# Two diffusion blocks in fp32: conditioning weights loaded and used in two parts, constant fills moved

### Which function is being tuned?

```python
# x (16, 128, 128), cond (16, 128), context (16, 120, 128); 16 heads of 8
c_proj = silu(c) @ W_mod + b_mod                     # six vectors of 128 for each sample
shift_a, scale_a, gate_a, shift_m, scale_m, gate_m = split(c_proj, 6)
x_norm = ln(x) * (1 + scale_a) + shift_a             # the first norm: needs two of the vectors
q, k, v = split(x_norm @ W_qkv + b_qkv, 3)
x = x + gate_a * (softmax(q @ k.T * scale) @ v @ W_proj + b_proj)
x = x + cross_attention(ln(x), ln(context))
x = x + gate_m * mlp(modulate(ln(x), shift_m, scale_m))
# second block: three norms, each with gamma, beta = split(cond @ ln_w.T + ln_b), six vectors more
# self-attention with rope, cross-attention with rope, mlp
```

### What was edited?

The load of `first` becomes three DMAs: the 16 columns of `condT` ahead of x, the weights of the first two vectors behind the first stream's x, the other ten behind the second stream's x. TensorE computes two products at once and ten in a new step `mods` behind the first Q product; VectorE adds the biases in the same two parts, and the waits follow. Of the zero fill of `Kd`, VectorE does the first half at the start and GpSimd the second half at the start. GpSimd's fill of `V`, which stood first, and the fills of `Qd` and `Ks`, which stood behind the first norm's deviation, now start once the first norm is written.

```diff
 SHIFT_A, MULT_A, ... = range(12)
 NV = 12
+MODS = 2
...
     plan = [st for _, _, st in sorted(steps, key=lambda x: x[:2])]
+    rest = Step("mods")
+    rest.late = [st for st in plan if st.kind == "q" and st.f == 0][0].late
+    plan.insert([st.kind for st in plan].index("q") + 1, rest)
...
+                at, width = WCOLS["condT"]
+                sp.dma_start(first[:, at:at + width], weights[:, at:at + width]).then_inc(S["small_in"], 16)
                 load_x(0)
-                sp.dma_start(first, weights[:, 0:W_FIRST]).then_inc(S["small_in"], 16)
+                sp.dma_start(first[:, 0:MODS * D], weights[:, 0:MODS * D]).then_inc(S["mod_in0"], 16)
                 sp.dma_start(W[:, 0:W_SECOND - W_FIRST], weights[:, W_FIRST:W_SECOND]).then_inc(S["weights_in"], 16)
-                for s in range(1, STREAMS):
+                load_x(1)
+                sp.dma_start(first[:, MODS * D:at], weights[:, MODS * D:at]).then_inc(S["mod_in1"], 16)
+                for s in range(2, STREAMS):
                     load_x(s)
...
-                def modulation():
-                    dve.wait_ge(S["mod_products"], 1)
-                    for v in range(NV):
+                def modulation(part):
+                    dve.wait_ge(S["mod_products"], part + 1)
+                    for v in (range(MODS), range(MODS, NV))[part]:
                         name = f"mod{v}" if v < 6 else f"ln{v - 6}"
                         one = 1.0 if v in (MULT_A, MULT_M, MULT_1, MULT_2, MULT_3) else 0.0
-                        dve.tensor_scalar(vec[:, :, v], ps_sc[:, 0, v * B:(v + 1) * B], bcol(name), one,
+                        dve.tensor_scalar(vec[:, :, v], ps_sc[:, part, v * B:(v + 1) * B], bcol(name), one,
                                           ALU.add, ALU.add).then_inc(S["vec_ready"], 1)
                 dve.memset(ps_ao[:, :], 0.0).then_inc(S["sums_zeroed"], 1)
+                dve.memset(f32(Kd[:, 0:GH, :]), 0.0).then_inc(S["zeros_ready"], 1)
...
                         norm(x[:, st.s, :, :], P, xn, 0, st.norm_no + 1, S["xn_ready"])
                         if st.k == 0:
-                            for g in range(2):
-                                dve.memset(f32(Kd[:, g * GH:(g + 1) * GH, :]), 0.0).then_inc(S["zeros_ready"], 1)
-                                if g == 0:
-                                    modulation()
+                            modulation(0)
+                    elif st.kind == "mods":
+                        modulation(1)
...
                 fill(0, minus_half[:, :], -0.5)
-                fill(1, V[:, :, :, :, :], 1.0)
+                pool.memset(f32(Kd[:, GH:H, :]), 0.0).then_inc(S["zeros_ready"], 1)
...
                         if st.norm_no == 0:
+                            pool.wait_ge(S["xn_ready"], CB)
+                            fill(1, V[:, :, :, :, :], 1.0)
                             fill(2, f32(Qd[0:SROWS, 0, :, :, :]), 0.0)
                             fill(3, f32(Ks[SROWS:SROWS + 1, :, :, :]), 1.0)
                             fill(4, f32(Qd[0:SROWS, 1, :, :, :]), 0.0)
...
                     elif st.kind == "xT":
                         act.wait_ge(S["misc_filled"], st.use + 1)
                         if st.k == 0:
+                            act.wait_ge(S["vec_ready"], MODS)
+                        elif st.spec["mult"] not in (None, MULT_A):
                             act.wait_ge(S["vec_ready"], NV)
...
+                def modulate(part):
+                    pe.wait_ge(S[f"mod_in{part}"], 16)
+                    for v in (range(MODS), range(MODS, NV))[part]:
+                        lhs, rhs = ((w_first("mod", v), silu[:, 2, :]) if v < 6 else
+                                    (w_first("ln", v - 6), condT))
+                        last = pe.matmul(ps_sc[:, part, v * B:(v + 1) * B], lhs, rhs, start=True, stop=True)
+                    last.then_inc(S["mod_products"], 1)
                 pe.wait_ge(S["silu_done"], 1)
-                for v in range(NV):
-                    lhs, rhs = ((w_first("mod", v), silu[:, 2, :]) if v < 6 else
-                                (w_first("ln", v - 6), condT))
-                    last = pe.matmul(ps_sc[:, 0, v * B:(v + 1) * B], lhs, rhs, start=True, stop=True)
-                last.then_inc(S["mod_products"], 1)
+                modulate(0)
...
+                    elif st.kind == "mods":
+                        modulate(1)
...
                             if st.f == 0:
                                 pe.wait_ge(S["fixed_ready"], 4)
+                                pe.wait_ge(S["vec_ready"], NV)
```

More of the change, by code:

```diff
@@ L408, in block_kernel @@
                  "rest_in", "stored", "dve_chain", "fixed_ready", "sums_zeroed", "exp_done", "silu_done",
+                 "mod_in0", "mod_in1",
                  "mod_products", "vec_ready", "var_ready", "vareps_ready", "rstd_ready", "xn_ready", "cn_ready",
```

### What did one profiled run look like?

How to read it: one execution, slowest core, us unless ns; L and a number is a source line. 1 busy time by engine, 2 the same in 40 slices (tenths; PEclk the granted TensorE clock), 3 DMA queues, 4 the chain that set the end, 5 groups by cost and what they waited for, 6 DMA issues and landing times.

```text
span 497.5 us, 10420 instructions
## 1 busy us (share of the span) xinstructions
PE 428.4 (86%) x3664; PEld 271.1 (54%) x3664; DVE 351.3 (71%) x938; ACT 289.2 (58%) x535; POOL 61.4 (12%) x74
## 2 busy tenths in 40 slices
PE   0466699999999989889979989999999998989886
PEld 0433355656666664555545545656566665746464
DVE  4979477888888973875966948997979895531331
ACT  1022177666666666476665575656566667677552
POOL 5711010103021210210011001010101102020130
PEclk9989599999999999999999999999999999999989
DMA  8727475552746543323425136256546463510001
GB/s 256 268 64 212 146 218 138 175 138 84 195 162 171 164 131 107 92 80 113 96 83 165 42 118 152 81 154 194 135 147 154 137 184 113 116 38 24 1 1 42
DMA packets 34410, 63.30 MB, mean 127 GB/s; under 512 B 5535, under 2 KB 9887, under 8 KB 34079
## 3 DMA queue, kind: packets, MB, share of 16 engines
q1 hardware_dynamic: 34071, 62.42, 43.7%
q10 hardware_dynamic: 288, 0.21, 0.1%
HBM read 31.81 MB, written 26.74 MB: 118 GB/s over the span
## 4 chain that ended last, share of the span: by engine, by line
PE 61%; DVE 21%; DMA 5%; issue 4%; ACT 3%; POOL 3%; SPq 2%; DVEq 0%; ACTq 0%
PE ps_max L910 10%; PE ps_ao L942 9%; PE ps_sc L930 9%; PE ps_misc L892 8%; DVE maxima L680 7%; PE ps_misc L987 5%; PE ps_misc L967 5%; PE ps_misc L950 4%; DVE xn L584 4%; PE ps_misc L854 4%; DVE stats L574 3%; PE ps_misc L973 3%; POOL rstd L739 2%; DMA Kd<-Kh 2%; PE ps_misc L899 2%
## 5 line engine op out<-in xcount | busy, mean ns | idle before, releaser
L680 DVE TENSOR_REDUCE maxima<-ps_max 128x4 f32<-128x512 f32 (+1 forms) x256 | 159.7, 665 | 54.7 <-PE ps_max L910 47.4
L824 ACT ACTIVATE PT<-ps_sc 128x512 f32<-128x512 f32 (+1 forms) x256 | 138.9, 596 | 66.9 <-PE ps_sc L930 65.3
L910 PE MATMUL ps_max<-Kd,Qh 128*128 128x512 f32 (+1 forms) x256 | 105.1, 479 | 15.0 <-DMA Kd<-Kh 9.7
L930 PE MATMUL ps_sc<-Qd,Ks 97*128 97x512 f32 (+1 forms) x256 | 93.5, 444 | 0.9 <-issue 0.9
L942 PE MATMUL ps_ao<-PT,V 120*9 120x128 f32 (+1 forms) x2048 | 80.0, 274 | 0.3
L910 PEld LDWEIGHTS ps_max<-Kd,Qh 128*128 128x128 f32 x256 | 44.5, 195 | 51.5 <-issue 19.6
L942 PEld LDWEIGHTS ps_ao<-PT,V 120*9 120x9 f32 (+1 forms) x2048 | 43.3, 90 | 38.2 <-issue 33.5
L736 POOL TENSOR_SCALAR vareps<-mv 128x4 f32<-128x4 f32 (+1 forms) x28 | 6.4, 229 | 414.8 <-DVE mv L577 414.8
L930 PEld LDWEIGHTS ps_sc<-Qd,Ks 97*128 97x128 f32 (+1 forms) x256 | 44.5, 187 | 17.1 <-issue 9.9
L811 ACT ACTIVATE xnT<-ps_misc,vec 128x128 f32<-128x128 f32 x80 | 30.1, 460 | 35.2 <-PE ps_misc L854 18.8
L892 PE MATMUL ps_misc<-xnT,W 128*128 128x512 f32 x72 | 37.8, 639 | 6.4 <-ACT xnT L811 6.4
(11 more groups left out here) (74 smaller groups left out, 441.6 us busy)
## 6 DMA issues: line engine op xcount, KB each, us to landing
Qd<-q_mem SPq DMA_DIRECT2D x128, 96.0 KB
k_mem<-Kh SPq DMA_DIRECT2D x16, 512.0 KB, 2.9
q_mem<-Qh SPq DMA_DIRECT2D x16, 512.0 KB, 2.9
Ks<-k_mem SPq DMA_DIRECT2D x8, 768.0 KB, 7.1
Ks<-k_mem SPq DMA_DIRECT2D x8, 720.0 KB, 6.6
k_mem<-Kl SPq DMA_DIRECT2D x16, 256.0 KB, 3.2
q_mem<-Ql SPq DMA_DIRECT2D x16, 256.0 KB, 3.3
Kd<-Kh SPq DMA_DIRECT2D x128, 16.0 KB
```

The source lines that it names most:

```text
L680: dve.tensor_reduce(dst, ps_max[:, st.k % MAX_BANKS, 0:HG * ns].rearrange("p (h k) -> p h k", h=HG), AX_X, ALU.max, negate=True).then_inc( ...
L824: act.activation(PT[0:ns, st.k % 4, :], ps_sc[0:ns, st.k % 2, :], ACT.Exp, scale=SCALE).then_inc(S["probs_ready"], 1)
L910: pe.matmul(ps_max[:, st.k % MAX_BANKS, 0:HG * ns], Qh[:, st.f % 2, st.b * P:(st.b + 1) * P], Kd[:, HG * st.n:HG * st.n + HG, st.b * ns:(s ...
L930: pe.matmul(ps_sc[0:ns, st.k % 2, :], Ks[:, st.f % 2, st.n, st.b * ns:(st.b + 1) * ns], Qd[:, half % 3, st.n % GP, :, st.b * P:(st.b + 1) ...
```

### What were the times without the change?

| | before |
|---|---|
| median of 3 runs | 498.83 us |
| the profiled execution, its own time | 499.31 us |
| its span | 497.5 us |
| TensorE matmuls busy | 428.4 us, 86% |
| VectorE busy | 351.3 us, 71% |
| ScalarE busy | 289.2 us, 58% |
| GpSimd busy | 61.4 us, 12% |
| mean granted clock of TensorE | 0.979 |

### What did the forecast say?

The prediction took the opening to be bound by a chain through all engines, not TensorE; 4.7 us kept at the second norm and more behind it made 6.9 us, so 498.8 - 6.9 = 491.9 us, range 488.8 to 495.0.

### What happened to the run time?

Run time went down by 1.5%.

The changed kernel takes 492.5 us in the median of 4 runs (490.14 to 493.38), against 499.12 us (4 runs, 498.73 to 501.75) for the kernel before. The ratio is 0.9849 with an interval of 0.9801 to 0.9897. The profiled execution took 493.38 us, its span is 491.6 us, 5.9 us less than the span before. The kernels of the experiments were timed later, beside new runs of the kernel before (median 500.04 us for the first four, on one chip; 500.81 us for the last, on another, where one of nine runs took 2195.67 us and is left out of the ratio), so they are compared with the change by their ratios.

What follows compares the result with a forecast made beforehand.

Steps and rivals of the forecast that it cites:

- The first activations: Opening, ScalarE: first activations start near 11 us, 14 us earlier, after the norm ends near 9.7 us and two vectors follow.
- the fills behind the first norm: Opening, GpSimd: fills of V, Qd and Ks take 15.7 us behind the first norm and end near 25.5 us.
- forecast 26.9: Second norm, behind GpSimd's fills and deviation: starts at 26.9 us against 31.64, so 4.7 us are kept.
- The first norm beside the fills: Opening, VectorE: four norm instructions take 6.87 us beside GpSimd's fills, the next norm's four 1.11; the change takes this out.
- The sum, 6.9 us: At the store of the next unit's low K: near 38 us against 44.94, which makes 6.9 us.
- came back behind it: Behind the second norm: 2.2 us more expected by the store of the second unit's low K.
- The reason that was forecast: First unit's maxima: key copies that paced them are issued in the wait, so twelve maxima run at VectorE's pace.
- SyncE's queue full from that store on: From the store of the next unit's low K, the issuing queue is full before and after the change.
- The lead should reach the end: From about 61 us on: TensorE is nearly full in fixed order, so the 6.9 us lead reaches the end, 491.9 us.
- The feared other side: Opening: fills hold small vector instructions, key copies queue behind weights, first scores no earlier, worse TensorE clock: 500.5 us; slower 0.03.

### Why was the prediction right, and where it was off?

The measured gain, 499.12 to 492.5 us, comes from the opening: the first exponential of the attention scores starts at 54.99 us instead of 62.62, a lead of 7.63 us. The main cause is that VectorE's row of work ahead of the first activations is emptied (they start at 11.05 us instead of 24.78) and that the key copies, the second norm and the maxima behind them come earlier with it. Either half of the change gives most of the gain by itself: with only the fills moved, and the weights loaded and used in one part, the kernel took 493.69 us, a ratio of 0.9866; with only the weights split and all fills as before, 494.39 us, a ratio of 0.9895; the whole change has 0.9849. Before the change VectorE did four things in a row ahead of the first activations: it waited 3.16 us for a small instruction that a GpSimd fill held, took 6.87 us over a norm that takes 1.11, filled half of Kd with zeros (3.47 us, and 0.8 us to get started) and added twelve biases; another 3.47 us of zeros stood ahead of the second norm. The change empties this row into the time when x is still under way.

- **The first activations, forecast near 11 us.** They start at 11.05 us instead of 24.78. The norm ends at 9.84 us where 9.7 was forecast.
- **Most of those 14 us are lost to the fills behind the first norm, forecast to end at 25.5 us.** They end at 25.71 us, are the whole chain of waits from 9.9 us up to there, and the second norm starts at 27.26 us (forecast 26.9). This was tested from both sides. Starting the activations 5.1 us later left the second norm at 27.32 us. Moving the last two fills, 7.1 us, behind the second norm put that norm at 20.61 us, the first exponential 3.8 us further ahead, and the time at 489.28 us, a ratio of 0.9776 where the change has 0.9849.
- **The two parts of the change overlap.** With the split load and products alone the ratio was 0.9895 and the first exponential 4.06 us earlier; the zero fills of Kd alone 0.9920 and 3.29 us; all fills without the split 6.33 us; all together 7.63 us. Where the key copies started at 24.74 or 25.25 us (29.16 before), SyncE's issues passed most of it on. Where they started at 20.56 us or sooner, the end of GpSimd's fills bounded the second norm, and a further 5 us at the activations (20.56 to 15.43 us for the first copy) give 1.3 us.
- **The first norm beside the fills.** The forecast counted a norm free of the fills among what is won. It is in the trace (6.87 to 1.11 us) but, once the rest of the change is made, not needed: with GpSimd's wait for that norm taken out, it took 5.20 us again and the kernel 491.78 us, a ratio of 0.9828.
- **The sum, 6.9 us at the point where SyncE stores the low part of K of the second unit (the second attention layer in the plan).** That store came 6.3 us earlier, at 38.62 us instead of 44.94; the forecast had 38. The second norm gave 4.4 us of it where 4.7 were expected, and 1.9 us came back behind it where 2.2 were expected. The reason that was forecast holds: twelve of the 16 key copies of the first unit were issued by 24.9 us, where before the change the first was issued at 29.16. The forecast also had SyncE's queue full from that store on. The traces agree: from the store to the load of the maxima into `Qd`, at 51.49 us instead of 58.60, the queue has no gap over 0.6 us in either kernel. The first score follows that load by 2.70 us (3.25 before), and TensorE is idle for 2.73 us ahead of it. So in the changed kernel SyncE's row sets the first score, 7.66 us earlier than before, though TensorE had begun the last maxima ahead of it 10.6 us earlier (50.60 against 61.20 us). The profile names no releaser for this wait; that it is the load is read from the kernel's code and the order of times.
- **"The lead should reach the end" was the step that was off.** The forecast carried a lead of 6.9 us unchanged through a TensorE that is nearly full from about 61 us on. (In the page of the kernel before, TensorE is busy 6 tenths in the fifth slice too, which ends at 62.2 us, and nearly full from the sixth on, so this premise holds.) Its sum counted no change of the granted clock. The first exponential was 7.63 us early and the profiled end 5.9 us. In the start of the scores 1.0 us goes: the low clock lasts to 59.0 us behind a first score at 54.19, 4.8 us, where before it lasted to 64.1 behind one at 61.85, 2.3 us. The low stretch has moved by 5.1 us, the scores by 7.66. With all fills moved and the weights in one load, the low clock stretches lay differently (46.2 to 53.0 and 56.4 to 59.8 us), and the lead dipped there from 6.33 to 5.64 us and was back at 6.53 us some ten us later. Around 200 us another 1.5 us goes to one stretch of 3.5 us at a granted clock of 0.51 that the kernel before did not have there. Whether the stretch at 200 us has to do with the change is open; with GpSimd's wait for the first norm taken out the kernel had none there and one of 3.4 us at 434 us, with the zero fills of `Kd` alone there was one near 437 us (a granted clock of 0.53 from 437.0 to 440.5), and in the other three kernels there was none at these places. Of the four runs of the changed kernel the fastest, 490.14 us, had the highest mean clock, 0.983, the others 0.965 to 0.976.
- **Luck in the number.** That it came so close is in part luck, as errors of both signs are in it: 0.6 us less than forecast at the store, 1.3 us gained between there and the first exponential, 1.7 us lost from there to the end. The profiled ends are 5.9 us apart, the medians 6.6, where 6.9 was forecast.
- **The feared other side.** The small vector instructions were not held: the ten bias additions took 1.52 us in the middle of a fill of Qd. The early key copies landed no sooner for being issued early: issued from 15.43 us they were first used at 25.35, just as the 1792 KB of weights issued at 6.23 us landed (19.1 us later). In the kernel with the conditioning weights in one load they were issued from 20.56 us and first used at 24.71. But the second norm was later still, and the first scores started 7.66 us earlier instead of no earlier. With two fills behind that norm these copies became the limit of the first maxima (6.33 us in the chain).

What the fills hold is seen best in the norm: four `tensor_scalar` instructions from SBUF to SBUF take 1.11 us alone and 5.20 to 7.18 us beside GpSimd's fills, two of them ending with each fill, while `tensor_scalar` from PSUM, `reciprocal` and VectorE's own fills run at their usual time. The Trainium skill, "SBUF — State Buffer", section "Who interferes with whom", says that VectorE in a 2-port mode and GpSimd exclude each other from a shared pair of ports for whole instructions, and "VectorE: DVE Perf Modes", section "Why PSUM operands drop a tier", that a PSUM operand rules this mode out. This case's traces agree: 6.87 us for the norm, 0.15 us each for the bias additions from PSUM beside a 3.5 us fill, where they take 0.14 us each without one.

### What carries over to other kernels?

When a change frees one engine, follow the next in-order engine to the point where the first one needs it again: here 13.7 us at the first activations became 4.4 us at the second norm, because the constants had moved behind the first norm and still stood ahead of the second one's deviation in GpSimd's row. Constants that are needed late belong behind the last early thing that their engine has to deliver, and fills can use the time of the first load. Judge two halves of a change by running each alone: at the first exponential 4.06 us (the split) and 6.33 us (the fills) made 7.63 us, not 10.4.

### What did the runs show of the hardware?

- A held VectorE instruction does not show as idle time before it but as a long duration: in the kernel before 3.0 to 3.6 us each for four instructions that take 0.34 us alone, pairs of them overlapping. The GpSimd fills beside them were not slowed (3.50 to 3.54 us, 3.51 us alone).
- TensorE can be granted 1.2 GHz for one stretch of 3.5 us in the middle of work in which it is busy 3.46 us, behind 9.7 us in which it was busy 7.31 us. That cost about 1.5 us. The kernel before, busy 7.16 us in the 9.6 us of the same work, kept 2.4 GHz behind it.
- Copies issued 5.1 us earlier were not there earlier: the key copies of the first attention layer were first used at 25.35 us when issued from 15.43 us, and at 24.71 us when issued from 20.56 us. In the first case 1792 KB of weights issued ahead of them landed at about 25.3 us, in the second at about 23.2.
- GpSimd's fill of the one partition of `Ks` (1x4096) took 3.51 us, as much as those of 96x4096 and 128x4096; the fill of 128x1728 took 1.54 us.
